# Routed slots' stage of a two-layer mixture of experts: the order of loads and splits at its two ends

**Profile.** The page is one execution under the profiler, slowest core; times in us unless marked ns, Lnnn a source line. Parts: engine busy times, 40 slices in busy tenths (PEclk is TensorE's granted clock), DMA queues, the critical chain, the costliest instruction groups (busy, mean ns, idle before and its releaser), DMA issues.

```text
span 1101.8 us, 18368 instructions
## 1 busy us (share of the span) xinstructions
PE 999.3 (91%) x4720; PEld 767.1 (70%) x4721; DVE 615.0 (56%) x1001; ACT 310.2 (28%) x588; POOL 336.2 (31%) x460
## 2 busy tenths in 40 slices
PE   7999999499999999999979999999899999999900
PEld 5778887366666666666658888888687887888700
DVE  5767645445555555555446554765565544666534
ACT  4412224233333333333342222332311111111100
POOL 0000023423333332000026531121333336767175
PEclk9999999689999999999999999999999999999955
DMA  8711256868787878333358884444754457999897
GB/s 314 257 42 39 77 191 209 266 209 269 233 254 235 249 237 256 110 110 107 110 200 288 268 253 142 135 135 123 232 170 144 147 169 244 322 320 312 266 287 241
DMA packets 144312, 225.10 MB, mean 204 GB/s; under 512 B 15225, under 2 KB 76153, under 8 KB 144137
## 3 DMA queue, kind: packets, MB, share of 16 engines
q1 hardware_dynamic: 113880, 125.38, 34.1%
q0 software_dynamic: 28368, 95.44, 28.7%
q10 hardware_dynamic: 2016, 3.67, 1.0%
HBM read 145.79 MB, written 78.64 MB: 204 GB/s over the span
## 4 chain that ended last, share of the span: by engine, by line
PE 78%; DMA 10%; POOL 5%; DVE 3%; issue 3%; ACT 1%; SPq 1%; ACTq 0%; POOLq 0%; DVEq 0%
PE ps_gu L1055 28%; PE ps_o L1055 22%; PE ps_o L1152 11%; DMA x_slots<-gather_ring 3%; POOL last_z L813 3%; PE ps_hT L973 2%; PE ps_gu L973 2%; PE ps_xT L973 2%; PE ps_yT L973 2%; POOL gather_ring L813 1%; PE ps_o L1002 1%; PE ps_r L1030 1%; PE ps_yT L1191 1%; PE ps_o L1103 1%; PE ps_r L1191 1%
## 5 line engine op out<-in xcount | busy, mean ns | idle before, releaser
L1055 PE MATMUL ps_gu<-gu_w,rows_T 128*128 x852 | 242.3, 434 | 7.1 <-DVE rows_T L1825 6.0
L1055 PE MATMUL ps_o<-ffn_w,rows_T 128*128 x936 | 237.3, 402 | 3.9 <-DVE rows_T L1825 2.6
L1055 PEld LDWEIGHTS ps_gu<-gu_w,rows_T 128*128 128x128 f32 x852 | 163.9, 193 | 74.7 <-issue 41.2
L1055 PEld LDWEIGHTS ps_o<-ffn_w,rows_T 128*128 128x128 f32 x936 | 170.5, 189 | 40.9 <-issue 5.5
L813 POOL DMA_INDIRECT gather_ring<-in_x,idx x71 | 72.3, 1018 | 285.9 <-DMA x_slots<-gather_ring 169.9
L1152 PE MATMUL ps_o<-down_w,hid_T 128*128 x284 | 137.4, 607 | 13.2 <-DMA down_w<-in_L_cond_w_down 12.4
L1825 DVE TENSOR_TENSOR rows_T<-ps_xT,rows_T 128x512 fp32r<-128x512 f32 x126 | 86.8, 689 | 87.9 <-ACT rows_T L1366 87.5
L1366 ACT ACTIVATE rows_T<-ps_xT 128x512 fp32r<-128x512 f32 x126 | 75.8, 602 | 115.2 <-PE ps_xT L973 103.1
L2010 DVE TENSOR_TENSOR res<-ps_o,bias 128x512 f32<-128x512 f32 x78 | 53.9, 691 | 90.3 <-PE ps_o L1055 74.6
L1055 PE MATMUL ps_gu<-sh_w,rows_T 128*128 128x512 f32 x384 | 98.9, 403 | 2.5 <-DVE sh_w L1650 1.9
L1055 PE MATMUL ps_gu<-x_T,sh_w 128*128 128x512 f32 x384 | 91.2, 391 | 0.0
(11 more groups left out here) (189 smaller groups left out, 1287.2 us busy)
## 6 DMA issues: line engine op xcount, KB each, us to landing
ffn_slots<-res SPq DMA_DIRECT2D x78, 256.0 KB, 2.5
rows<-x_slots SPq DMA_DIRECT2D x284, 64.0 KB
cond_slots<-res SPq DMA_DIRECT2D x71, 256.0 KB, 2.9
x_slots<-gather_ring POOLq DMA_DIRECT2D x35, 512.0 KB, 5.4
x_in<-in_x SPq DMA_DIRECT2D x8, 1024.0 KB, 7.7
we_raw<-in_L_ffn_We SPq DMA_DIRECT2D x32, 256.0 KB, 4.3
gu_raw<-in_L_cond_w_gate SPq DMA_DIRECT2D x8, 512.0 KB, 4.2
down_w<-in_L_cond_w_down POOLq DMA_DIRECT2D x4, 1024.0 KB, 9.7
```

The source lines that it names most:

```text
L1055: ins = pe.matmul(dst, lhs(l, c), rhs(r, c), start=n == 0, stop=n == len(steps) - 1)
```

**Old kernel.**

| what | value |
|---|---|
| median of three executions | 1103.94 us |
| the profiled execution: its time, its span | 1103.5 us, 1101.8 us |
| TensorE busy, mean granted clock | 999.3 us (91%), 0.962 |
| VectorE, ScalarE, GpSimd busy | 615.0, 310.2, 336.2 us |
| TensorE matmuls on `down_w`: idle before them | 13.2 us, 12.4 of it for the load of `down_w` |
| one slot in the steady part | 4.74 us (from one start of gate and up to the next, 535.39 to 540.13) |
| last matmuls of the shared expert's first half | end near 190.2 us |
| VectorE: turn of a slot's rows, their low part, low part of one expert's weights | 1.1, 0.7, 2.3 us |
| VectorE: the two steps of a slot's hidden rows | 0.42 us each |

**Reference program.**

```python
# layer 1: x (4096 x 512), 8 experts of hidden width 256, shared expert of hidden width 512
logits = (x @ wt.T + repeat(g @ wg.T)) / 2
topk_w, topk_idx = top_k(softmax(logits), 2); topk_w /= topk_w.sum(-1)
gp    = leaky(einsum('th,ehm->etm', x, w_gate));  up = einsum('th,ehm->etm', x, w_up)
y_all = einsum('etm,emh->eth', gp * up, w_down)
y     = sum over the 2 chosen experts of topk_w * y_all
y     = y + leaky(x @ sw_gate) * (x @ sw_up) @ sw_down
# layer 2: top 2 of 8 experts of We (512 x 512) with bias be on y; the result is added to x
```

**Patch.** The last two loads of `down_w` (experts 4 to 7) go from GpSimd's queue, where they stood before slot 16's gather, to SyncE's queue, ahead of the stores of tiles 12 and 14. Each waits for the low split of the raw weights whose room it takes; raw 4, 5 and 6 change places for that. On VectorE and ScalarE the splits of the first slots' rows go ahead of some of the weights' splits. At the other end the shared down weights are loaded with the shared up weights early in the stage, the shared gate weights one step of the program earlier, and ScalarE splits the gate weights one step earlier, after that step's hidden rows.

```diff
--- before.py
+++ after.py
@@ -252,9 +252,9 @@
             raw_at(e, big_at + e * W_EXPERT + W_EXPERT // 2)
         raw_at(3, down_at + 3 * W_EXPERT // 2)
         until(shared_at)
-        raw_at(6, down_at + W_EXPERT)
-        for e in (4, 5):
-            raw_at(e, shared_at + (e - 3) * W_EXPERT // 2)
+        raw_at(4, down_at + W_EXPERT)
+        for e in (5, 6):
+            raw_at(e, shared_at + (e - 4) * W_EXPERT // 2)
         until(work_at)
         at(shared_at)
         gather_ring = sb("gather_ring", [P, 2, GROUP, D], F32)
@@ -385,6 +385,7 @@
         raw_loaded = {e: (x_loaded[e % 4], 16 * (XBLOCKS // XBUF) + 32 * (1 + e // 4)) for e in range(E - 1)}
         raw_loaded[7] = gu_loaded, 32
         slot_loaded = (small_in, 64), (x_loaded[3], 64)
+        down_late, DOWN_LATE = gu_loaded, 32
         gu_hi = sem("gu_hi")
         gu_lo = sem("gu_lo")
         down_loaded = sem("down_loaded")
@@ -495,8 +496,6 @@
         HI_STEPS = {6: 0, 7: 7, 10: 1, 13: 2}
         LO_STEPS = {9: 0, 10: 7, 11: 1, 14: 2}
 
-        DOWN_AFTER = 16
-
         def splits_before(e):
             return SPLIT_ORDER.index(e)
 
@@ -609,6 +608,12 @@
                     sp.wait_ge(s_gu_done, 2 * KC * (b + 1))
                     load_raw(b)
                 for t in range(XB):
+                    if b == KEPT // XB - 1 and t % 2 == 0:
+                        n = 2 + t // 2
+                        sp.wait_ge(gu_lo, splits_before(6 - n) + 1)
+                        sp.dma_start(down_w[:, 2 * n:2 * n + 2, :, :].rearrange("p e k h -> p (e k) h"),
+                                     w_down[2 * n:2 * n + 2].rearrange("e (k p) h -> p (e k) h", p=P)
+                                     ).then_inc(down_late, 16)
                     store_p(b * XB + t, t % 2)
                 if b == 1:
                     sp.wait_ge(routed[0], 1)
@@ -637,14 +642,14 @@
             for s in range(4):
                 slot_step(s, s)
             sp.wait_ge(gu_lo, GU_ALL)
-            load_shared([1])
+            load_shared([1, 2])
             last = NS - 5
             run(sp, slot_step, 4, last - last % 4, 4)
             for s in range(last - last % 4, last):
                 slot_step(s, s % 4)
+            load_shared([0])
             for s in range(last, NS - 3):
                 cond_step(s, s % 2)
-            load_shared([0])
 
             sp.wait_ge(turned[0], NS)
             for j in range(HALF, HALF + 2):
@@ -685,7 +690,6 @@
                         load_p(c + 2, k)
 
             sp.wait_ge(out_done[0], NS)
-            load_shared([2])
             for c in range(2):
                 load_p(c, c, first=True)
             for j in range(HALF, HALF + OWN_LAG + 1):
@@ -879,10 +883,6 @@
 
             for s in range(NS):
                 group = s // GROUP
-                if s == DOWN_AFTER:
-                    pool.wait_ge(gu_lo, GU_ALL)
-                    for n in range(2, DOWN_LOADS):
-                        load_down(n)
                 if s % GROUP == 0:
                     if group >= 2:
                         pool.wait_ge(x_stored[group % 2], 16 * (group // 2))
@@ -1169,7 +1169,8 @@
                     turn_hidden(s - 1, first=s == 1)
                 if s >= 2:
                     if s == 2:
-                        pe.wait_ge(down_loaded, 16 * DOWN_LOADS)
+                        pe.wait_ge(down_loaded, 32)
+                        pe.wait_ge(down_late, DOWN_LATE + 32)
                     down(s - 2, s % 2, first=True)
             run(pe, cond_step, 4, NS - 1, 2)
             for s in range(NS - 1, NS + 2):
@@ -1488,9 +1489,9 @@
 
             act.wait_ge(s_gu_done, 2 * UNITS)
             gu_high(3)
-            gu_high(5)
             act.wait_ge(s_p_done, HALF - XB + 1)
             rows_hi(0, 0, first=True)
+            gu_high(5)
             for j in range(HALF - XB, HALF - 1):
                 b_p_copy(j)
             act.wait_ge(s_p_done, HALF)
@@ -1512,11 +1513,11 @@
             for s in range(NS - 1, NS + 2):
                 if s < NS:
                     leak_slots(s, s % 2)
-                if s == NS:
+                if s - 1 < NS:
+                    hidden_T(s - 1)
+                if s == NS - 1:
                     act.wait_ge(gu_done, NS)
                     split_shared(1, [0])
-                if s - 1 < NS:
-                    hidden_T(s - 1)
                 if s == NS:
                     s_rows_hi(HALF, 0)
                     load_x(HALF + 2, 0)
@@ -1902,15 +1903,15 @@
 
 
             turn_rows(0, 0, first=True)
+            rows_lo(0, 0, 0)
             gu_low(4)
+            turn_rows(1, 1)
             gu_low(3)
-            rows_lo(0, 0, 0)
-            turn_rows(1, 1)
+            rows_lo(0, 1, 1)
             gu_low(5)
-            rows_lo(0, 1, 1)
+            turn_rows(2, 0)
             gu_low(6, counts=GU_AHEAD)
             hidden(0, 0, first=True)
-            turn_rows(2, 0)
             rows_lo(0, 2, 0)
             hidden(1, 1)
             run(dve, cond_step, 2, NS - 1, 2)
```

**Predicted.** The prediction took TensorE, without idle time in mid-stage at 4.74 us a slot, to bound the kernel, so gains at both ends add: 1103.9 - 4 (start) - 6 (end) = 1094 us, range 1088 to 1101.

**Effect.** Change in run time: -0.52%.

| | before | after |
|---|---|---|
| median of 20 executions each | 1104.85 us | 1099.34 us |
| lowest and highest | 1101.36, 1109.62 | 1095.62, 1103.48 |
| profiled execution, span | 1101.8 us | 1100.0 us |
| TensorE busy, mean granted clock | 999.3 us, 0.962 | 1002.4 us, 0.957 |

The ratio is 0.9948, with a 95% interval of 0.9935 to 0.9962: 5.7 us faster, 4.2 to 7.2.

A forecast was written before the change was run, and what follows sets the result against it.

The forecast's parts named there:

- in the middle of the stage TensorE has no idle time: Middle of the routed slots' stage: TensorE is never idle, at 4.74 us a slot, so time saved at either end stays saved.
- The removed wait for the down weights: Start of the stage: TensorE's 12.38 us wait until 222.25 for the last down weights goes, their loads landing near 204.
- the new wait in its place: Start of the stage: stores of tiles 12 to 15 and slot 2's load stand behind 1 MB loads; slot 2 lands near 207.
- the 4 put down: Start of the stage: first down matmuls near 218 instead of 222.25, a gain of 4 us.
- The end's gain: End of the stage: 5 us from the rows' wait and slow down matmuls, perhaps 1 us from earlier combining; 6 us together.
- the slow down matmuls: End of the stage: most of the slow 3.64 us of four down matmuls at the low clock goes; others take 1.88.
- The further 1 us for the earlier combining: End of the stage: ScalarE's 5.43 us wait for shared down weights goes, the first combining comes earlier, adding perhaps 1 us.

**Why the prediction was right, and where a step of it was wrong.**

The prediction was 1094 us, 10 us below the time of before; measured were 1099.34 against 1104.85 us, 5.7 us faster (4.2 to 7.2). The direction and the range, 1088 to 1101, held; the forecast gain was 1.7 times the measured one. A part of that is luck: a loss of 5.8 us was not foreseen at all, and a start that gained 2 us more than was put down for it hid some of it.

**The main cause of the outcome:** the change gains at both ends of the routed slots' stage, 6 us at the start (7.6 counted from the end of the shared half before it, which came 1.6 us later in this trace) and 4.6 us at the end, and loses 5.8 us in between, where it loads the shared down weights right behind the shared up weights. These 2 MB make a slot's rows late near 250 us, TensorE stands idle 4.28 us instead of 1.10, and its clock drops. 7.6 + 4.6 - 5.8 gives 6.4 us, near the measured 5.7; the two profiled executions themselves end only 1.8 us apart, as 1.6 us go before the stage and 2.9 behind it. With the down weights loaded 16 slots later and nothing else changed, the kernel took 1093.9 us against 1104.32, a ratio of 0.9889 (0.9852 to 0.9926) instead of 0.9948 (0.9935 to 0.9962).

**The step that failed** was that "in the middle of the stage TensorE has no idle time", so that time saved at either end stays saved. By the traces the down matmuls of the second slot came 5.95 us earlier and gate and up of the last slot only 0.16 us earlier. The trace of before had the sign: VectorE already waited 3.80 us for a slot's rows at 253.37, just after the load of the up weights alone, and TensorE 1.10 us behind it. The prediction counted the early load only as a gain at the end. From the second slot's down matmuls to the last slot's gate and up the kernel before takes 315.5 us, the changed one 321.3, the changed one with the shared weights' loads and splits put back 315.0, and the changed one with only the down weights' load moved back by 16 slots 316.6.

**The removed wait for the down weights, and the new wait in its place,** were told rightly: the 12.38 us wait went, stores and slot rows behind the 1 MB loads took most of it. ScalarE's wait for a store grew from 1.69 to 8.03 us. The third slot's rows were put near 207 and turned at 208.88; its gate and up were put near 212.5 and started at 214.18; the first down matmuls were put near 218 and started at 218.65. Their start came 3.6 us earlier, as forecast, but the gain at the next slot's down matmuls was 5.95 us instead of the 4 put down: the work now ran at the full clock (the first down matmuls 1.88 us, not 3.78, gate and up behind them 3.37, not 4.24), and the sum had left that out. With the two down loads moved behind the stores and the third slot's rows, the store's wait was 2.19 us and the kernel took 1091.76 us against 1104.32 (ratio 0.9893, 0.9851 to 0.9934). By the trace 3.5 us of that come from the order of stores, rows and loads, which was the start's remaining wait. With the start of the change alone the kernel took 1095.91 us against 1104.32 (ratio 0.9919, 0.9890 to 0.9948), no slower than the whole change.

**The end's gain** was put at 6 us. The waits that it named went, 3.46 us for tile 16's rows and 5.43 us for the shared down weights, and the slow down matmuls took 1.98 us instead of 3.64. From gate and up of the last slot to gate and up of tile 16 the time went from 16.19 to 11.61 us, 4.6 us less. The further 1 us for the earlier combining isn't seen: the next gate and up took 4.62 us instead of 3.06. With this end alone, early 2 MB included, the kernel took 1103.88 us against 1104.32 (ratio 0.9994, 0.9970 to 1.0018). By its trace the stall gave back 3.0 of the 4.6 us that the end brought; the times allow that and more.

**Why the rows come late:** the late rows' load is issued right behind the two shared loads, and VectorE waits 6.98 us for it. With the down weights' load issued by GpSimd instead, at 238.92 and so 1.1 us behind the start of the rows' load (237.80), VectorE still waited 5.89 us and TensorE was idle 3.19 us instead of 4.28, at 1096.27 us against 1102.06 (ratio 0.9939, 0.9915 to 0.9963). So standing in line on one queue is at most a small part of it; the rest is the bytes that pass through the DMA engines beside the rows: with the load 16 slots later VectorE waited 2.71 us, 4.3 us less, and 1.05 MB at the 305 GB/s moved in that stretch would take 3.4 us (an estimate). The Trainium skill, in "DMA: Bandwidth & Descriptors", section "Issuing engines are not separate DMA queues", says that transfers end up on the same 16 DMA engines and interleave there, whichever engine issued them. The trace agrees: changing the queue took 1.1 us off the wait for the rows, taking the bytes away 4.3 us.

**What stays open:** why the clock fell in one trace and not in another after like waits (gate and up at the end took 4.62 us after 1.92 us idle, and 3.07 us after 1.96 us idle in the kernel with the down weights' load 16 slots later), why the stall was smaller with the end alone than with the whole change (TensorE idle 2.58 us instead of 4.28), and where 1.3 us of the gain at the end of the stage went in the profiled execution.

**What to carry to other kernels.**

A load moved to where "nothing waits" still takes its share of the DMA engines there: look up in the trace of before what the load already standing in that place does to its neighbours, and expect a second one to do more of it. Put large loads behind the small ones that the pacing engine needs next, and apart from each other. When two halves of a change are put in together, measure each alone: here the start alone was no slower than both. Saved time counts only from one marker to the next; compare several markers of both traces before summing the gains of the ends.

**What the runs showed of the hardware.**

A short idle stretch can cost more than itself through the clock. In the changed kernel 4.28 us idle were followed by 12 gate and up matmuls in 5.29 us, where before they took 3.07 us after 1.10 us idle; the mean granted clock was 0.53 from 253.25 to 258.50, near the lower of its two levels of 1.2 and 2.4 GHz (half and full). Of the 5.8 us lost there, 3.2 are added idle time and 1.9 are the clock: the next slot's gate and up start 6.66 us after these, where 4.74 is the steady step.

The same 12 matmuls at the granted clock of half and of full speed took 5.48 and 3.06 us. The Trainium skill, in "TensorE: Matmul & The Clock Gate", section "HAM oscillation — how this bites in real kernels", describes a loop in which each wait for a DMA lets the clock fall, so that the work behind it starts slow. The trace agrees for the wait of 4.28 us; after the one of 1.10 us the granted clock stayed at 1.00.

In the changed kernel the DMA engines moved up to 428 GB/s in slices of 0.5 us between 234 and 254, but 305 and 301 GB/s over the 10 us from 236 and from 246. With only the shared up weights loaded there they moved 295 and 234 GB/s (all of the shared weights' loads put back), or 314 and 222 (only the down weights' load moved 16 slots later). So the second 1 MB did not raise the rate of the first 10 us; it filled the next 10, and the 64 KB row loads came later with it.
